# Two turns that open with products of the rounded tokens and two contexts, and VectorE's bias and weight centring moved

**Profiler page.** One profiled execution on the slowest core, in us unless ns is written; L12 is line 12 of the kernel. 1 busy time (PEld: TensorE's weight loads), 2 busy tenths in 40 slices (PEclk: granted clock), 3 DMA queues, 4 the chain that ended last, 5 costly groups with the idle time before them and its releaser, 6 DMA issues.

```text
span 121.3 us, 1894 instructions; the slowest of 8 cores (120.6 to 121.3 us)
## 1 busy us (share of the span) xinstructions
PE 111.5 (92%) x651; PEld 100.9 (83%) x651; DVE 96.6 (80%) x227; ACT 61.9 (51%) x130; POOL 33.5 (28%) x53
## 2 busy tenths in 40 slices
PE   6898999999999999999969999999799999999910
PEld 6777988878988888999948888999699999999700
DVE  0676588999776999979697979866988989778882
ACT  4143548495937414236985117319965414544650
POOL 6054000000440722499307130850002200022071
PEclk9999999999999999999999999999999999999997
DMA  3999989999200000063000000360000030300303
GB/s 98 180 258 275 349 208 305 131 128 290 80 0 0 5 0 0 8 159 96 0 0 5 0 0 0 90 168 1 0 8 0 0 130 0 135 0 0 130 3 130
DMA packets 10777, 10.21 MB, mean 84 GB/s; under 512 B 1808, under 2 KB 10512, under 8 KB 10768
## 3 DMA queue, kind: packets, MB, share of 16 engines
q1 hardware_dynamic: 9968, 9.12, 28.5%
q0 software_dynamic: 512, 0.79, 2.6%
q10 hardware_dynamic: 288, 0.20, 0.5%
HBM read 6.95 MB, written 1.57 MB: 70 GB/s over the span
## 4 chain that ended last, share of the span: by engine, by line
PE 58%; DVE 18%; DMA 7%; SPq 5%; issue 4%; ACT 4%; POOL 1%; DVEq 0%; ACTq 0%
PE bank L383 30%; PE bank L423 10%; PE bank L481 9%; DMA w_raw<-_L_gnn_W_lin_turned_dram 5%; PE bank L551 5%; SPq L324 4%; DVE hT L905 3%; PE bank L431 2%; DVE nT L911 2%; PE bank L350 2%; DMA hT_full<-z_blocks 2%; DVE z_blocks L899 2%; DVE c_bn L977 2%; ACT hT L656 1%; DVE em_full L961 1%
## 5 line engine op out<-in xcount | busy, mean ns | idle before, releaser
L383 PE MATMUL bank<-hT,w 128*128 128x512 f32 (+1 forms) x270 | 53.6, 351 | 1.9 <-DVE hT L905 1.9
L383 PEld LDWEIGHTS bank<-hT,w 128*128 128x128 f32 x270 | 43.4, 188 | 8.9 <-DVE hT L905 2.6
L668 ACT ACTIVATE nT<-bank 128x512 fp32r<-128x512 f32 (+1 forms) x30 | 15.1, 511 | 17.2 <-PE bank L383 17.2
L423 PE MATMUL bank<-w,hT 128*128 128x384 f32 x117 | 22.0, 337 | 0.0
L423 PEld LDWEIGHTS bank<-w,hT 128*128 128x128 f32 x117 | 20.0, 188 | 0.4 <-ACT hT L620 0.2
L481 PE MATMUL bank<-nT,hT 128*128 128x256 f32 x144 | 18.8, 284 | 0.0
L911 DVE TENSOR_TENSOR nT<-bank,nT 128x512 fp32r<-128x512 f32 (+1 forms) x30 | 16.9, 576 | 1.8 <-ACT nT L668 1.2
L481 PEld LDWEIGHTS bank<-nT,hT 128*128 128x128 f32 x144 | 18.2, 191 | 0.2 <-DVE nT L911 0.2
L1290 POOL TENSOR_TENSOR w<-w_raw,w 128x1152 fp32r<-128x1152 f32 x3 | 8.1, 2695 | 31.4 <-ACT w L612 31.4
L674 ACT ACTIVATE h_lin<-lin_full 128x384 fp32r<-128x384 f32 x15 | 7.7, 522 | 11.5 <-DVE lin_full L917 11.5
L1298 POOL DMA_DIRECT2D hT_full<-z_blocks x16 | 9.0, 567 | 8.2 <-DVE z_blocks L899 8.2
(11 more groups left out here) (87 smaller groups left out, 128.7 us busy)
## 6 DMA issues: line engine op xcount, KB each, us to landing
x_in<-in_x_dram SPq DMA_DIRECT2D x8, 192.0 KB, 7.5
w_raw<-in_L_gnn_W_left_dram SPq DMA_DIRECT2D x2, 576.0 KB, 6.9
w_raw<-in_L_gnn_W_right_dram SPq DMA_DIRECT2D x2, 576.0 KB, 10.7
out_dram<-z SPq DMA_DIRECT2D x3, 384.0 KB, 2.4
hT_full<-z_blocks SPq DMA_DIRECT2D x16, 48.0 KB, 2.1
hT_full<-z_blocks POOLq DMA_DIRECT2D x16, 48.0 KB, 2.1
w_raw<-_L_gnn_W_lin_turned_dram SPq DMA_DIRECT2D x3, 192.0 KB, 4.7
w_raw<-_L_gnn_W_lin_turned_dram SPq DMA_DIRECT2D x1, 576.0 KB, 11.6
```

Source lines behind the costliest of these rows:

```text
L383: mm = pe.matmul(project_bank(k, first, end), w[ws][:, layer, m, o, c * 128:(c + 1) * 128], hT[g][hs][:, o, first * S:end * S], start=(i = ...
L423: mm = pe.matmul(linear_bank(t, b)[:, 0:H], hT[g][hs][:, c, b * S:(b + 1) * S], w[ws][:, layer, LIN, c, :], start=(i == 0 and not own_bias ...
L668: act.activation(nT[HI][:, c, first:end, m, :], project_bank(k, first, end).rearrange("p (b i) -> p b i", i=S), ACT.Copy).then_inc(project ...
```

**Old kernel.**

| | before |
|---|---|
| median of 3 runs | 123.47 us |
| profiled execution, its own time | 123.01 us |
| its span (slowest of 8 cores; the others from 120.6) | 121.3 us |
| PE matmul busy | 111.5 us, 92% |
| DVE busy | 96.6 us, 80% |
| ACT busy | 61.9 us, 51% |
| POOL busy | 33.5 us, 28% |
| chain that ended last | PE 58%, DVE 18%, DMA 7%, SP's queue 5%, issue 4%, ACT 4% |

**Computes.**

```python
h = jnp.maximum(_layernorm(x), 0.0)                  # 64 graphs x 128 tokens x 384
for l in range(2):
    m_left = einsum('bsh,oh->bso', h, W_left[l]);  m_right = einsum('bsh,oh->bso', h, W_right[l])
    u_left = einsum('bih,bjh->bij', h, m_left) / temper
    u_right = einsum('bih,bjh->bij', h, m_right) / temper
    u = u_left * adj_tri + u_left * diag_mask + u_right * swapaxes(adj_tri, 1, 2)
    delta_exp_u = exp(u) * adj
    attention = delta_exp_u / (sum(delta_exp_u, axis=2, keepdims=True) + 1e-10)
    h_lin = einsum('bsh,oh->bso', h, W_lin[l]) + b_lin[l]
    h = relu(_layer_norm(matmul(attention, h_lin), ln_a[l], ln_b[l]))
out = x + h
```

**Patch.** Turn 2's first block and turn 3's first two blocks are split: the two passes that read only HI tokens run first, then two contexts of the turn before, then the pass that reads LO tokens. VectorE sums the fourth `linear` of a turn before it makes the LO tokens, and takes context statistics ahead of the first projection in turn 2. In turn 3 ScalarE takes each context's square ahead of a projection. The bias is centred by `tensor_tensor` with a broadcast mean in place of `tensor_scalar`; the weight statistics are spread over three places of turn 1, the means come after the first `score_add`, and ScalarE rounds that weight before the fourth `linear`.

```diff
 # TensorE: project_pass runs one pass; PASSES = HI*HI, HI*LO, LO*HI (weight, tokens)
+            def project_high(t, k, end=GROUP):
+                bank_wait(t, k, 0)
+                for ws in (HI, LO):
+                    project_pass(t, k, 0, end, ws, HI)
+            def project_low(t, k, end=GROUP):
+                project_pass(t, k, 0, end, HI, LO).then_inc(project_mm, 1)
...
                 for k in range(BLOCKS):
-                    project(t, k)
-                    if k == early - 1:
+                    if t == LAST - 1 and k == 0:
+                        project_high(t, k)
+                        context(t - 1, 0)
+                        context(t - 1, 1)
+                        project_low(t, k)
+                    else:
+                        project(t, k)
+                    if t == 1 and k == 1:
                         context(t - 1, 0)
                         context(t - 1, 1)
...
-            for k in range(BLOCKS):
+            project_high(LAST, 0, 2)
+            project_high(LAST, 1, 2)
+            context(LAST - 1, 0)
+            context(LAST - 1, 1)
+            project_low(LAST, 0, 2)
+            project_low(LAST, 1, 2)
+            for k in range(2, BLOCKS):
                 project(LAST, k, 0, 2)
-                if k in (1, 3):
-                    context(LAST - 1, k - 1)
-                    context(LAST - 1, k)
+                if k == 3:
+                    context(LAST - 1, 2)
+                    context(LAST - 1, 3)
 # ScalarE
                 linear(t, 2)
+                if t == 1:
+                    weight(len(WEIGHTS) - 1)
                 linear(t, 3)
                 if t == 1:
-                    weight(len(WEIGHTS) - 1)
                     act.wait_ge(bias_centred, 1)
...
-            for k in range(BLOCKS):
+            for k in range(2):
+                context_square(LAST - 1, k)
                 project(LAST, k, 0, 2)
-                if k in (1, 3):
-                    context_square(LAST - 1, k - 1)
-                    context_square(LAST - 1, k)
+            for k in range(2, BLOCKS):
+                project(LAST, k, 0, 2)
+                if k == 3:
+                    context_square(LAST - 1, 2)
+                    context_square(LAST - 1, 3)
 # VectorE
-                dve.tensor_scalar(own, own, bias_mv[:, 0:1], None, ALU.subtract).then_inc(bias_centred, 1)
+                dve.tensor_tensor(own, own, bias_mv[:, 0:1].to_broadcast([128, H]),
+                                  ALU.subtract).then_inc(bias_centred, 1)
...
-                for k in range(early):
-                    project(t, k)
+                if t == 1:
+                    project(t, 0)
+                    project(t, 1)
                 context_stats(t - 1, 0)
                 context_stats(t - 1, 1)
                 if t == 1:
                     bias_centre()
+                else:
+                    project(t, 0)
                 project(t, early)
...
                 if t == 1:
-                    weight_statistics(len(WEIGHTS) - 1, 0, 2)
+                    weight_statistics(len(WEIGHTS) - 1, 0, 1)
...
                 linear_sum(t, 0)
                 if t == 1:
-                    weight_statistics(len(WEIGHTS) - 1, 2, CH)
-                    weight_centre()
+                    weight_statistics(len(WEIGHTS) - 1, 1, 2)
                 linear_low(t, 0)
                 score_mask(t, 0)
                 score_add(t, 0)
+                if t == 1:
+                    weight_statistics(len(WEIGHTS) - 1, 2, CH)
+                    weight_centre()
                 linear_sum(t, 1)
...
                 exponent_mask(t, 1)
+                linear_sum(t, 3)
                 for c in range(CH):
                     z_moved_low(t - 1, c)
-                linear_sum(t, 3)
```

More of the change, by code:

```diff
@@ L359, in wait_hT, with project_pass @@
                     pe.wait_ge((zturn_hi, zturn_lo)[half], CH * (g + 1))
-            def project(t, k, first=0, end=GROUP):
+            def project_pass(t, k, first, end, ws, hs):
                 layer, g = layer_of(t), group_of(t)
@@ L364, in project, with late, bank_wait @@
                 n = WEIGHTS.index((layer, m))
+                if k == 0 and (hs == LO or ws == HI):
+                    wait_hT(t, hs)
+                if c == 0 and ws == LO:
+                    pe.wait_ge(weight_lo[n], 1)
+                if c == 0 and ws == HI and hs == HI:
+                    pe.wait_ge(weight_hi[n], 1)
+                opens, closes = (ws, hs) == (HI, HI), (ws, hs) == (LATE_LOW if late(t, k, first) else PASSES)[-1]
+                for o in range(CH):
+                    mm = pe.matmul(project_bank(k, first, end), w[ws][:, layer, m, o, c * 128:(c + 1) * 128],
+                                   hT[g][hs][:, o, first * S:end * S], start=(opens and o == 0),
+                                   stop=(closes and o == CH - 1))
+                return mm
+            def late(t, k, first):
+                return first == 0 and (t == LAST - 1 and k == 0 or t == LAST and k < 2)
+            def bank_wait(t, k, first):
                 if t == 0 and k < 3:
@@ L371, in project @@
                     pe.wait_ge(project_lo, blocks_done(t, k, first) - 3)
[L372 to L385, removed]
-                mm.then_inc(project_mm, 1)
+            def project(t, k, first=0, end=GROUP):
+                bank_wait(t, k, first)
+                for ws, hs in PASSES:
+                    mm = project_pass(t, k, first, end, ws, hs)
+                mm.then_inc(project_mm, 1)
+            def project_high(t, k, end=GROUP):
[4 more added lines that the diff above has]
+                project_pass(t, k, 0, end, HI, LO).then_inc(project_mm, 1)
             def last_bias():
```

**Estimate beforehand.** TensorE, busy 92% of the span, was taken as the bound, with 1.9 us of waits for LO tokens. Gains of 0.65 us in turn 2 and 0.55 in turn 3 made 1.2 us: 122.25 us, 8 in 10 between 121.6 and 123.1.

**After the run.** Run time went down by 1.1%.

The changed kernel took 122.07 us (median of 12 runs, 121.76 to 123.13) against 123.53 us for the kernel before, run beside it (12 runs). The ratio is 0.9886, 95% interval 0.9855 to 0.9917: faster by 1.41 us by the ratio (the medians differ by 1.46).

The account below looks back on a forecast made before the run.

Parts of the forecast that it names:

- this cause: Openings of turns 2 and 3: contexts and HI products fill TensorE's waits for LO tokens; 1.2 us gained.
- Turn 2's LO tokens: Turn 2's first block: LO tokens end near 62.6 instead of 62.2, leaving 0.35 us idle; 0.65 us gained.
- The centring counted as zero: Bias and weight moves: off the path or given back behind the exponentials; counted as zero.
- Turn 3: Turn 3's start: LO tokens end about 1.2 us later than 87.88, 0.35 us left idle; 0.55 us gained.
- The rest: From turn 3's opening to the last products: TensorE hardly waits, so both gains reach the end, 1.2 us.
- VectorE's added work in turns 1 and 3: With postponed LO tokens, delays masks, moved tokens and bank releases beyond the gaps' return: 123.9 us; chance of slower 0.07.

**Why the prediction came close, and what in it was wrong.**

**The cause.** The kernel became 1.41 us faster (ratio 0.9886) because work that TensorE had to do anyway was put where it waited for the LO tokens. By the starts of its products it stood idle ahead of the LO products for 1.22 us in turn 2 and 1.04 us in turn 3 before, and for about 0.16 us in each after, while its busy time stayed at 111.5 to 111.6 us. With turn 2's opening alone changed the stretch from turn 2's first product to the last context became 0.39 us shorter, with turn 3's opening alone 0.93 us, and with both 1.33 us; the bias and weight centring, put back alone, made the kernel no slower (ratio 0.9873, interval 0.9858 to 0.9887). The prediction named this cause and gave it 1.2 us. That the total came so near was in part luck: two gains were larger than it said (turn 2's opening 1.07 us in place of 0.65, turn 3's 0.90 in place of 0.55), and a loss of 0.64 us that it did not count took most of that back.

**Turn 2's LO tokens, wrong.** The prediction let them end 0.4 us later, since the fourth linear sum now stands ahead of them on VectorE, and so counted 0.35 us of idle time and a gain of 0.65. They did not end later: from turn 2's first HI product to the LO products it is 2.61 us before and 2.62 after. VectorE's three instructions took 2.10 us before because each waited for ScalarE's in-place pass on the same tokens: it started 0.10 us after the end of that pass, three times. After the change they started 0.22 us later and ran back to back in 1.89, the last again 0.10 us after ScalarE's last pass, which ended at 61.37 before and 61.38 after. The sum went into time in which VectorE had been waiting. The whole of the two contexts, 1.07 us, was gained at this point, and about 0.16 us was left idle.

**The centring counted as zero, wrong.** The prediction said that the bias and weight moves lie off the path or are given back. ScalarE now rounds the layer-1 linear weight earlier, so GpSimd's subtraction for it (2.69 us) starts 0.36 us ahead of VectorE's low half of the fourth h_lin; that instruction took 2.74 us in place of 0.55, and TensorE's last context waited for it (0.40 us in the view of waits, 0.64 by starts). With GpSimd's instruction held back until VectorE was done, and nothing else changed, the kernel took 121.03 us (ratio 0.9833) and turn 2 became 0.64 us shorter: that is what the collision cost, and why turn 2 kept 0.45 us of its 1.07. Putting the centring back regains only 0.20 us, because then the low half of the bias runs into the same GpSimd instruction. The kernel before has that collision too: its bias instruction took 2.73 us from 64.70 while GpSimd ran from 64.33. TensorE did not wait there, so it could be read as harmless; when the contexts moved ahead, VectorE's time behind it came onto the path.

**Turn 3, mis-sized.** The prediction had the LO tokens end 1.2 us later and 0.35 us of idle time left, for a gain of 0.55. They ended 0.88 us later ((88.36 - 85.80) - (87.88 - 86.20)), 0.21 us of the difference because the three instructions again took 1.89 us and not 2.10. The idle time to be filled was longer, too: 1.04 us by starts, where the prediction took 0.88 from the timeline's ends. The twelve HI products and two contexts filled all but about 0.16 us of the 2.61 us up to the first LO product: 0.90 us gained on most cores, 0.95 at most.

**The rest, right.** From turn 3's first linear product to the last context every core takes 18.98 to 18.99 us before and after: nothing that was gained was given back there. The prediction warned that VectorE's added work in turns 1 and 3 could delay masks and bank releases by more than the gaps return; turn 1 became 0.05 us shorter instead.

**What to carry to other kernels.**

When a wait has been filled, look at what stands next on the engine that used to be waited for: an instruction that was stretched without cost can become the next wait. A duration far above that of its neighbours of the same form (2.74 us beside 0.55) is a wait in disguise, and the views of waits, which count idle time, do not list it; look for what another engine ran in the same interval. The profile models the ends of TensorE's products, so the idle time listed can miss a part of a wait (0.40 us listed of 0.64): compare starts. Before a moved instruction is counted as later, see whether it was waiting between its parts: such slack can take in what is put ahead of it.

**What the runs showed of the hardware.**

Beside GpSimd's `tensor_tensor` of 128x1152, about 2.7 us long, a VectorE instruction with both inputs in SBUF ended only after GpSimd's had: in the changed kernel at 66.34, 0.41 us after GpSimd's 65.93, in the kernel before at 67.43, 0.42 us after 67.01. It took 2.73 or 2.74 us on all eight cores of both. Beside a shorter `tensor_scalar` of GpSimd, from 56.20 to 57.47 in the changed kernel, an instruction of 128x256 with two SBUF inputs (L1006) ran from 56.31 to 57.08: it took 0.77 us in place of 0.42, but ended before GpSimd's. VectorE's instructions that read a PSUM bank were not stretched: beside GpSimd's 64.28 to 66.95 in the run that held it back, two context statistics took 1.03 us and two projections 1.29, as they did without GpSimd at their side. The Trainium skill, SBUF — State Buffer, section "Who interferes with whom", states that a VectorE instruction with two SBUF inputs contends with a GpSimd instruction that reads SBUF, as its second input comes through the read interface that they share. The trace agrees, with 2.74 us against 0.55.

Writing the bias centring as `tensor_tensor` with a broadcast mean does not evade this: beside GpSimd's subtraction in turn 1 it took 1.59 us, where `tensor_scalar` took 1.38 before and 1.39 when put back. The row after the change, with GpSimd's:

```profile
40.22 2.67 POOL L1329 TENSOR_TENSOR w<-w_raw,w 128x1152 fp32r<-128x1152 f32 x1 [5.32 <-ACT w L641]
...
41.71 1.59 DVE L880 TENSOR_TENSOR bias_row<-bias_row,bias_mv 128x384 f32<-128x384 f32 x1
```

It ends 0.41 us after GpSimd's 42.89, as the two instructions of 2.73 and 2.74 us do. That turn 1 is 0.05 us shorter all the same comes from the centring's other moves, for it went when they were put back together; which of them gives it was not tried.
